# The path record of an alignment table moved from GpSimd, ScalarE and VectorE to TensorE, and the expert weights split earlier

### What is the reference?

```python
def _dtw_cost(D):
    row0 = jnp.cumsum(D[0])
    def row_step(prev_row, d_row):
        first = d_row[0] + prev_row[0]
        def col_step(left, inp):
            d_ij, up, diag = inp
            r = d_ij + jnp.minimum(jnp.minimum(up, left), diag)
            return (r, r)
        _, rest = lax.scan(col_step, first, (d_row[1:], prev_row[1:], prev_row[:-1]))
        row = jnp.concatenate([first[None], rest])
        return (row, row)
    _, rows = lax.scan(row_step, row0, D[1:])
    return jnp.concatenate([row0[None], rows], axis=0)

def _backtrack(R, T1, T2):      # T1 + T2 - 1 steps from the last cell
    ...
    choice = jnp.argmin(jnp.stack([cd, cu, cl]))      # diagonal, up, left
    ni = jnp.where(choice <= 1, i - 1, i)
    nj = jnp.where((choice == 0) | (choice == 2), j - 1, j)
...
def _align_one(small, large):
    D = _pairwise_euclidean(small, large)
    R = _dtw_cost(D)
    i_idx, j_idx, valid = _backtrack(R, T_small, T_large)
    contrib = small[i_idx] * valid[:, None].astype(small.dtype)
    return jnp.zeros((T_large, d), dtype=small.dtype).at[j_idx].add(contrib)
...
# x [4, 512, 128], ctx_1024 [4, 77, 128]
x = x + _L0_xattn_ref(_layernorm(x), ctx_1024, ctx_1024, mask, ...)   # 16 heads of 8, rms norm of q and k
x = x + _L0_ffn_ref(_layernorm(x), w_gate, w_up, w_down)             # 384 hidden, int8 weights
x = x + _L1_xattn_ref(ctx_1024, _layernorm(x))                       # the table and its path
x = x + _L1_ffn_ref(_layernorm(x), gate_w, w1, w2, w3)               # 8 experts of 256, top 2
```

### What does the change do?

GpSimd and ScalarE's third operation leave the record. For each pair of waves TensorE forms both differences in PSUM, eight f32 matmuls against the identity and its negative (`steps_between`); the two rows of a partition go to different output partitions, so that the record stands on 128 partitions. ScalarE writes the two signs as f16 (`signs`), TensorE sums the column code, the negated sign and a far value in PSUM by three f16 matmuls (`codes`), and VectorE runs one maximum scan of 128 columns over 128 partitions (`last_left`), two waves after the pair. The transposes of the record read f16 and are fewer (`ways_T`). The search for the cell where the two halves meet sums both halves in PSUM. GpSimd's constants and the filling of WS move ahead of its wait for the bias, and it makes both parts of the eight experts' weights before the norm of the first FFN.

```diff
+    FAR = 16.0 * SL
+    PAIRS = [(k, min(2, NS - k)) for k in range(0, NS, 2)]
+    VB = (5, 7)
+    DF = [1] + [(6, 4)[b % 2] for b in range(1, len(PAIRS))]
+    BESTB = 2
...
-        MM = sb("MM", [HB, NM, RW, CB])
-
-        WAY = SQ[0:HB, :].rearrange("p (a r n) -> p a r n", a=NM, r=RW)
-        AT = QN[0:HB, :].rearrange("p (a r n) -> p a r n", a=NM, r=RW)
-        FX = PT[0:HB, :, :, :].rearrange("p h c t -> p (h c t)")[:, 3 * SL:3 * SL + RW * (1 + W)].rearrange("p (r n) -> p r n", r=RW)
-        J4 = sb("J4", [HB, W])
+        MM = sb("MM", [HB, RW, NM * CB])
+
+        US, LS = (sb(n, [P, 2, 2 * CB], F16) for n in ("US", "LS"))
+        FX = sb("FX", [P, 1 + W], F16)
+        JR, JL = sb("JR", [2, W], F16), sb("JL", [2, P], F16)
+        jtmp = WS[0:2, 0, 0:W]
+        NEG, FARI, NEGF = sb("NEG", [P, P], F16), sb("FARI", [P, P], F16), sb("NEGF", [HB, HB])
+        SEL = sb("SEL", [P, 5 * NI], F16)
...
+            step.link(G.iota(jtmp[0:1, :], pattern=[[4, W]], base=0, channel_multiplier=0, allow_small_or_imprecise_dtypes=True))
+            step.link(G.memset(JR[:, :], 1.0))
+            step.link(G.tensor_copy(JR[0:1, :], jtmp[0:1, :]))
+            step.link(G.iota(jtmp[:, 0:P], pattern=[[0, P // 32], [-4 * CB, 32]], base=-int(FAR), channel_multiplier=0,
+                             allow_small_or_imprecise_dtypes=True))
+            step.link(G.tensor_copy(JL[:, :], jtmp[:, 0:P]))
+            step.link(G.memset(JL[0:1, :], 1.0))
+            step.link(G.tensor_scalar(NEG[:, :], ident[:, :], -1.0, None, ALU.mult))
+            step.link(G.tensor_scalar(FARI[:, :], ident[:, :], FAR, None, ALU.mult))
+            step.link(G.tensor_scalar(NEGF[:, :], ident[0:HB, 0:HB], -1.0, None, ALU.mult))
+
+            for n, c in enumerate((0, HB, 32, HB + 31)):
+                step.link(G.tensor_copy(SEL[:, n * NI:(n + 1) * NI], ident[:, c:c + NI]))
+            step.link(G.memset(SEL[:, 3 * NI:3 * NI + 1], 0.0))
+            G.memset(SEL[:, 4 * NI:5 * NI], 0.0).then_inc(c_path, 1)
...
+            pool.wait_ge(kb_ok, 2)
+            for r in range(RW + 1):
+                for c in range(0, 1 + W + CB, 600):
+                    step.link(G.memset(WS[:, r, c:min(c + 600, 1 + W + CB)], BIG))
+            step.link(G.memset(WS[0:1, 0, 0:1], 0.0))
+            G.memset(WS[32:33, 0, 0:1], 0.0).then_inc(ws_ok, 1)
...
-            step.link(G.memset(WS[:, :, :], BIG))
-            step.link(G.memset(WS[0:1, 0, 0:1], 0.0))
-            ins = G.memset(WS[32:33, 0, 0:1], 0.0)
-            ins.then_inc(ws_ok, 1)
-            pool.wait_ge(ws_ok, 1)
-
-            for h in range(2):
-                step.link(G.iota(J4[32 * h:32 * (h + 1), :], pattern=[[4, W]], base=0, channel_multiplier=-4 * CB,
-                                 allow_small_or_imprecise_dtypes=True))
-            step.link(G.iota(JO[:, :], pattern=[[1, QO * P]], base=0, channel_multiplier=0, allow_small_or_imprecise_dtypes=True))
-            step.link(G.tensor_scalar(JO[:, :], JO[:, :], core_c[:, 2:3], 4.0, ALU.add, ALU.mult))
-            step.link(G.tensor_scalar(JO[HP:P, :], JO[HP:P, :], -1.0, float(4 * (SL - 1)), ALU.mult, ALU.add))
-
-            step.link(G.memset(level[0:32, :], 1.0 / BIG))
-            step.link(G.memset(level[32:HB, :], -1.0 / BIG))
+            pool.wait_ge(ld_w13, 16)
+            pool.wait_ge(dpre, 16 * RW)
+            for e in range(NE):
+                step.link(G.tensor_copy(W13H[:, e, :], W13[:, e, :]))
+                G.tensor_tensor(W13L[:, e, :], W13[:, e, :], W13H[:, e, :].bitcast(F32), ALU.subtract).then_inc(w_lo, 1)
...
-            def where(k):
-                at = k * CB
-                pool.wait_ge(sign_ok, k + 1)
-                G.tensor_tensor(AT[:, k % NM, :, :], bc(J4[:, at:at + CB].unsqueeze(1), [HB, RW, CB]), AT[:, k % NM, :, :],
-                                ALU.subtract).then_inc(way_ok, 1)
-
-            for k in range(NS):
-                at = k * CB
-                if k:
-                    where(k - 1)
-                pool.wait_ge(sum_ok, k + 1)
-                if k >= NM:
-                    pool.wait_ge(f_ok, k - NM + 1)
-                G.tensor_tensor(AT[:, k % NM, :, :], WS[:, 0:RW, at + 1:at + 1 + CB], WS[:, 0:RW, at:at + CB], ALU.subtract).then_inc(
-                    up_ok, 1)
-                G.tensor_tensor(WAY[:, k % NM, :, :], WS[:, 1:RW + 1, at:at + CB], MM[:, k % NM, :, :], ALU.subtract).then_inc(along_ok, 1)
-            where(NS - 1)
-
-            pool.wait_ge(f_ok, NS)
+            pool.wait_ge(f_ok, len(PAIRS))
...
-            for e in range(NE):
-                pool.wait_ge(w_hi, e + 1)
-                G.tensor_tensor(W13L[e], W13[:, e, :], W13H[:, e, :].bitcast(F32), ALU.subtract).then_inc(w_lo, 1)
...
-            def sign(k):
-
-                act.wait_ge(up_ok, k + 1)
-                nc.scalar.activation(AT[:, k % NM, :, :], AT[:, k % NM, :, :], ACT.Sign, bias=tiny[:, :]).then_inc(sign_ok, 1)
-
-                act.wait_ge(along_ok, k + 1)
-                nc.scalar.activation(WAY[:, k % NM, :, :], WAY[:, k % NM, :, :], ACT.Sign, bias=level[:, :]).then_inc(leave_ok, 1)
-                act.wait_ge(leave_ok, k + 1)
-                nc.scalar.activation(WAY[:, k % NM, :, :], WAY[:, k % NM, :, :], ACT.Relu, scale=FAR).then_inc(left_ok, 1)
+            def signs(b):
+
+                nw = PAIRS[b][1] * CB
+                act.wait_ge(along_ok, b + 1)
+                if b >= 2:
+                    act.wait_ge(v_ps2, b - 1)
+                nc.scalar.activation(US[:, b % 2, 0:nw], PS[:, DF[b], 0:nw], ACT.Sign, bias=tiny[:, :]).then_inc(sign_ok, 1)
+                nc.scalar.activation(LS[:, b % 2, 0:nw], PS[:, DF[b], 2 * CB:2 * CB + nw], ACT.Sign, bias=level[:, :]).then_inc(left_ok, 1)
 
             def turned_round(w):
                 act.wait_ge(sum_ok, w + 1)
-                copy(RV[:, w - pf, :], WS[0:32, rf + 1, (w + 1) * CB:w * CB:-1]).then_inc(rv_ok, 1)
+                copy(RV[:, w - pf, :], WS[:, rf + 1, (w + 1) * CB:w * CB:-1]).then_inc(rv_ok, 1)
 
             for w in range(NS):
                 if w == 1:
                     act.wait_ge(c_walk, 1)
-                if w >= 1:
-                    sign(w - 1)
                 if w >= pf:
                     turned_round(w)
-                elif w >= 4 and w % 2 == 0 and w < 4 + 2 * NE:
-
-                    act.wait_ge(ld_w13, 16)
-                    copy(W13H[:, w // 2 - 2, :], W13[:, w // 2 - 2, :]).then_inc(w_hi, 1)
-                if w >= FB_W + LAG and (w - LAG) % FB_W == 0:
-                    ways_out((w - LAG) // FB_W - 1)
-            act.wait_ge(bw_ps, 1)
-            copy(BW[:, :, :], PS[0:HP, 4, 0:2 * NB].rearrange("p (b j) -> p b j", j=2)).then_inc(bw_sb, 1)
-            sign(NS - 1)
-            for n in range((NS - 1 - LAG) // FB_W, -(-NS // FB_W)):
+                if w % 2 == 0 and w >= 2:
+                    signs(w // 2 - 1)
+                if w >= FB_W + OUT_LAG and (w - OUT_LAG) % FB_W == 0:
+                    ways_out((w - OUT_LAG) // FB_W - 1)
+            signs(len(PAIRS) - 1)
+            for n in range((NS - 1 - OUT_LAG) // FB_W, -(-NS // FB_W)):
...
-            def last_left(k, r):
-
-                if k >= 0:
-                    at = k * CB
-                    dve.wait_ge(way_ok, k + 1)
-                    dve.wait_ge(left_ok, k + 1)
-                    if k:
-                        dve.wait_ge(f_ok, k)
-                    ins = V.tensor_tensor_scan(FX[:, r, 1 + at:1 + at + CB], WAY[:, k % NM, r, :], AT[:, k % NM, r, :],
-                                               FX[:, r, at:at + 1] if k else 0.0, ALU.add, ALU.min)
-                    if r == RW - 1:
-                        ins.then_inc(f_ok, 1)
+            dve.wait_ge(c_walk, 1)
+
+            def last_left(b):
+
+                at, nw = PAIRS[b][0] * CB, PAIRS[b][1] * CB
+                dve.wait_ge(v_ps2, b + 1)
+                if b:
+                    dve.wait_ge(f_ok, b)
+                V.tensor_tensor_scan(FX[:, 1 + at:1 + at + nw], PS[:, VB[b % 2], 0:nw], BS[:, 0, 0:nw],
+                                     FX[:, at:at + 1] if b else 0.0, ALU.max, ALU.max).then_inc(f_ok, 1)
 
             def wave(k):
-                at, m, b = k * CB, MM[:, k % NM, :, :], k - LAG
+                at, m = k * CB, MM[:, :, k % NM * CB:(k % NM + 1) * CB]
                 if k < OUTER:
                     dve.wait_ge(fed_ok, k + 1)
                 elif OUTER < k < FIRST:
@@ -896,7 +891,7 @@
                 elif k in CUTS:
                     dve.wait_ge(dld[CUTS.index(k)], 16)
                 if k >= NM:
-                    dve.wait_ge(way_ok, k - NM + 1)
+                    dve.wait_ge(along_ok, (k - NM) // 2 + 1)
                 for r in range(RW):
                     step.mark(V.tensor_tensor(m[:, r, :], WS[:, r, at:at + CB], WS[:, r, at + 1:at + 1 + CB], ALU.min))
                     step.wait()
@@ -907,36 +902,30 @@
```

(177 more changed lines are left out.)

22 lines of the change are left out of this document (8 added, 14 removed).

### What does the profiler show before the change?

One profiled execution on the slowest core, in us unless ns is written; L12 is line 12 of the kernel. 1 busy time (PEld: TensorE's weight loads), 2 busy tenths in 40 slices (PEclk: granted clock), 3 DMA queues, 4 the chain that ended last, 5 costly groups with the idle time before them and its releaser, 6 DMA issues.

```text
span 183.8 us, 2923 instructions; the slowest of 8 cores (181.4 to 183.8 us)
## 1 busy us (share of the span) xinstructions
PE 114.4 (62%) x932; PEld 89.9 (49%) x932; DVE 120.4 (65%) x460; ACT 72.0 (39%) x172; POOL 75.6 (41%) x167
## 2 busy tenths in 40 slices
PE   6989878979887794222232355553123336899993
PEld 2556747869764573222232245542011123389992
DVE  1576875213475378999999999975764444487553
ACT  3124532354523656766676666653000000132220
POOL 7730009970217217655666556669950000200000
PEclk9999999999999999555555555555555555699999
DMA  4888980000000001500000000000000000000000
GB/s 78 113 214 182 285 313 36 0 0 4 2 0 0 2 12 48 136 2 4 0 0 0 5 0 0 0 2 5 0 0 0 0 0 0 0 0 4 0 4 29
DMA packets 2558, 6.79 MB, mean 37 GB/s; under 512 B 512, under 2 KB 1774, under 8 KB 2286
## 3 DMA queue, kind: packets, MB, share of 16 engines
q1 hardware_dynamic: 2396, 6.34, 13.5%
q10 hardware_dynamic: 146, 0.27, 0.8%
HBM read 5.39 MB, written 1.21 MB: 36 GB/s over the span
## 4 chain that ended last, share of the span: by engine, by line
DVE 40%; PE 33%; issue 13%; ACT 6%; DMA 5%; SPq 1%; POOL 1%; POOLq 0%; DVEq 0%; ACTq 0%
PE PS L1046 30%; DVE PT L885 9%; DVE hit L943 9%; DVE MM L901 5%; DMA SM<-in_small_dram 5%; DVE WS L916 3%; DVE WS L906 2%; ACT QT L483 1%; DVE top L781 1%; PE PS L1150 1%; DVE bst L681 1%; DVE VX L730 1%; DVE XN L688 1%; DVE KB L765 1%; ACT PT L612 1%
## 5 line engine op out<-in xcount | busy, mean ns | idle before, releaser
L1046 PE MATMUL PS<-ident,PT 32*64 32x20 f32 x216 | 16.2, 266 | 23.2 <-DVE PT L885 23.2
L1046 PEld LDWEIGHTS PS<-ident,PT 32*64 32x64 f32 x216 | 14.3, 206 | 24.7 <-DVE WS L906 24.6
L1046 PE MATMUL PS<-idle 128*128 128x512 bf16 x53 | 20.8, 491 | 3.6 <-POOL idle L338 1.5
L943 DVE SCALAR_TENSOR_TENSOR hit<-JH,PS,FT 128x16 f32<-128x16 f32 x39 | 15.1, 388 | 11.8 <-PE PS L1046 11.8
L885 DVE TENSOR_TENSOR_SCAN PT<-SQ,PT,QN 64x64 f32<-64x64 f32 x52 | 21.8, 422 | 0.6 <-ACT SQ L635 0.5
L1046 PE MATMUL PS<-hs,blk 128*128 128x1 f16 x39 | 7.2, 186 | 19.3 <-DVE hit L943 19.3
L458 POOL TENSOR_TENSOR QN<-WS 64x128 f32<-64x128 f32 x27 | 10.6, 392 | 19.7 <-DVE WS L906 19.7
L906 DVE TENSOR_TENSOR_SCAN WS<-MM,WS,DP 64x64 f32<-64x64 f32 x44 | 16.6, 378 | 1.5
L412 POOL TENSOR_SCALAR std<-mv 128x2 f32<-128x2 f32 x5 | 1.2, 232 | 37.9 <-DVE mv L684 37.9
L483 ACT ACTIVATE XNT<-PS 128x256 f32<-128x256 f32 x5 | 1.9, 375 | 36.3 <-PE PS L1398 34.2
L630 ACT ACTIVATE QN<-QN,tiny 64x128 f32<-64x128 f32 x27 | 10.8, 401 | 11.6 <-POOL QN L458 11.6
(11 more groups left out here) (252 smaller groups left out, 307.3 us busy)
## 6 DMA issues: line engine op xcount, KB each, us to landing
MW<-in_moe_dram SPq DMA_DIRECT2D x1, 2048.0 KB, 14.0
MW<-in_moe_dram SPq DMA_DIRECT2D x1, 1028.0 KB, 15.7
cost_skewed<-bigs SPq DMA_DIRECT2D x2, 448.0 KB, 4.9
wi<-in_ffn_dram SPq DMA_DIRECT2D x1, 576.0 KB, 9.2
DP<-cost_skewed SPq DMA_DIRECT2D x1, 416.0 KB, 4.8
AW<-in_attn_dram ACTq DMA_DIRECT2D x1, 258.0 KB, 5.1
X<-in_x_dram SPq DMA_DIRECT2D x2, 128.0 KB, 4.1
CX<-in_ctx_dram SPq DMA_DIRECT2D x1, 243.5 KB, 5.7
```

Of the source, the lines that this page charges most:

```text
L943: V.scalar_tensor_tensor(hit[:, :, :], JH[:, :, :], came, bc(FT[:, i // RW:i // RW + NB, i % RW, i // RW].unsqueeze(2), [P, NB, 2]), ALU.i ...
L1046: return nc.tensor.matmul(o, l, r, start=start, stop=stop, **kw)
```

### How long did it take before?

| what | before |
|---|---|
| median time, 3 executions | 185.15 us |
| profiled execution: its time, span of the slowest core | 185.56 us, 183.8 us |
| busy: PE, DVE, ACT, POOL | 114.4, 120.4, 72.0, 75.6 us |
| first wave starts, last wave's second scan starts | 65.17 us, 120.14 us |
| walk back: first and last instruction on DVE (L943) | 125.71 us, 151.69 us |
| POOL adds the output bias to X (L386) | 28.03 us, waits from 11.1 us for DVE |
| POOL fills WS with BIG (L394), then column codes J (L401) | 4.58 us, 3.20 us |
| POOL's first rstd of the FFN norm (L412) | 46.42 us, after 5.77 us idle |
| PE clock granted, 60 to 70, 70 to 80, 80 to 150 us | 1.00, 0.72, 0.50 |

### What happened to the run time?

Change in run time: -1.7%.

The changed kernel takes 182.15 us (median of four executions, 181.92 to 182.43) against 185.4 us (now four executions too, 184.79 to 185.78); the ratio is 0.983, with an interval of 0.980 to 0.986. 177.3 us was forecast. The span of the slowest core fell from 183.8 to 180.7 us.

The account below looks back on a forecast made before the run. VectorE was taken to set the pace from 65 to 120 us. The terms -9 - 1 + 0.7 + 2 = -7.3 us, with half a microsecond from the first waves, led to 177.3 us, range 172.5 to 182.5.

Parts of the forecast that it names:

- The waves: In the 27 waves VectorE's pair takes 3.45 us instead of 4.14: 9 us less, plus half a microsecond from the first waves.
- The clock in the waves: In the waves TensorE, busier than before, would probably be granted the full clock again; eight f32 matmuls then take 2.1 us.
- The loss feared from the half clock: Rival in the waves: eight f32 matmuls take 4.3 us, a pair near 5, kernel about 194 us; slower given 0.07.
- the two output halves overlap: TensorE's f32 matmuls in the waves may overlap across output halves, a reason to doubt the slower case; no size given.
- Between the last wave and the walk: Between last wave and walk, eight more f32 and three f16 matmuls ahead of small chained ones cost TensorE 0.7 us.
- The walk: The walk goes about 1 us faster, as GpSimd's weight remainders, 1.23 us each, no longer run beside its first 16 rows.
- GpSimd ahead of the FFN: Before the FFN's norm, GpSimd's roundings and remainders, about 15 us, end near 48.5 us, wanted at 46.4: plus 2 us.

### Why the prediction named the right side and less than half of it came

The kernel went from 185.4 to 182.15 us, a gain of 3.2 us where nearly 8 were forecast. The gain comes from the waves, 6.5 us shorter with one record scan for two waves, and from the walk back, 5.2 us shorter, because GpSimd no longer holds it up. Two costs of about the same size make the missing part. In the last waves TensorE, at 1.2 GHz, sets the pace: the small matmuls that look for the meeting cell cost 4.4 us there and just behind, and nothing had been put down for them. And GpSimd's work ahead of the first FFN costs 5.9 us where 2 were forecast, the clock that TensorE loses while it waits counted in. That the kernel was faster at all is owed to luck in one term: had the walk given only the 1 us put down for it, the mean core would have gained nothing (an estimate: 4.0 - 4.2 us). Where no core is named, the stage figures below are means over the eight cores.

- **The waves: the pace was right, the stretch was not.** Forecast were 3.45 us for a pair of waves and 9.5 us for all. A pair took 3.28 us, better than that. But the stretch shrank by 6.5 us only. Wave 5 now comes before its costs' transfer has landed and waits 1.7 us (0.8 to 2.5). Two things meet there: the old pace would have covered most of it, and the transfer, issued 6.35 us after the first wave as before, took 3.4 us (2.6 to 4.2) where it had taken 2.5 (2.3 to 2.8); why it took longer stays open. And the last three pairs took 3.84, 4.58 and about 4.6 us. With the meeting search's small f32 matmuls left out, those pairs took 3.28 us too, the waves were 3.1 us shorter, and the kernel took 178.5 us. TensorE, at 1.2 GHz, had become the limit there. The step that failed is costing only VectorE's chain for all 27 waves, and TensorE's work by one average pair: the meeting search of the last eight waves was in neither.
- **The clock in the waves.** The prediction held that a TensorE so busy would be granted the full clock. It was not: on core 0 it was busy for 9.85 and 10.00 of 10 us from 100 to 120 us at a clock of 0.50. The Trainium skill ("TensorE: Matmul & The Clock Gate", section "What's actually happening") says that the clock follows how busy the engine was of late; these rows don't bear that out if the busy share of the profile is taken for it, and here the rows decide. The loss feared from the half clock, 194 us in all, didn't come either: eight f32 matmuls, put at 4.3 us at the half clock, took 1.71 us on core 0 at 1.2 GHz. The reason is what the prediction only held possible, that the two output halves overlap: passes for the two halves start within 10 ns of each other and take no longer than one (rows in the last section). One after the other the 16 passes would take about 3.4 us, an estimate from the 0.21 us between passes.
- **Between the last wave and the walk** 0.7 us were to be lost; it was 2.2 us (5.2 to 7.4). 1.3 us of the stretch went when the meeting search's matmuls were left out: TensorE comes out of the last wave behind with its work. The other 0.9 us fit the mechanism forecast, more matmuls in front of the small chained ones, but no run shows them by themselves.
- **The walk: right place, a fifth of its size.** It was put at 1 us and gave 5.2 (26.3 to 21.1). With only the eight subtractions put back beside the walk it took 26.6 us again, and the kernel 183.28 us. A step beside them takes 1.22 us instead of 0.53, that is, it waits for a whole GpSimd instruction; eight steps by 0.69 are 5.5 us. The prediction named GpSimd's subtractions of 1.23 us each, but laid them beside 16 steps as a slight slowdown. A step is two instructions in the trace (the operation and the read of its accumulator), and each subtraction covers one step, not two.
- **GpSimd ahead of the FFN: right place, less than half of the price.** 2 us were forecast. The norm's statistics to the norm itself grew by 3.4 us (GpSimd was done with the weights at 50.3 us on core 0, not 48.5: the constants and the fill of WS ended at 32.2 us, not 30). TensorE idled 4.5 us behind it, fell to 1.2 GHz, and the stretch to the first wave grew by another 1.7 us; with sixteen idle matmuls in that gap it kept 2.4 GHz and, on seven of the eight cores, the growth was gone while the delay stayed. With the subtractions out of the way both were gone, 5.1 us in all.
- **A cost that wasn't in the sum.** The first residual's statistics come 0.85 us later on average and 1.4 on the latest core (46.9 us against 45.5; that core also had the half clock from 14 to 21 us), because GpSimd's 1.6 us constants now run beside VectorE's preparation of the keys: a cast of 0.29 us took 1.42 and a subtraction of 0.29 took 1.65. In the kernel with only the eight subtractions put back beside the walk, moving these constants behind the FFN weights' casts brought the statistics 1.5 us earlier (183.28 to 181.06 us in all).

The sum over these, in the order of the program: 0.85 + 3.37 + 1.66 - 6.54 + 2.20 - 5.19 and -0.31 behind the walk are -3.96 us in the mean of the cores; the span of the slowest core, which makes the time and had the longest wait for wave 5's transfer (2.5 us), fell by 3.1. What stays open is how the late waves would run at the full clock, since the one fill of TensorE tried in the waves lost it there and took 186.17 us, and why wave 5's transfer is slower.

### What carries over to other kernels?

An engine that seems free isn't free of charge: before work is moved to GpSimd, look at which VectorE instructions will run beside it, since some of these wait for a whole GpSimd instruction. From this it would follow that short GpSimd instructions are cheaper neighbours than long ones; no run tried that by itself. Where an engine's pace is lifted, cost the busiest stretch of every other engine at the clock that it has now, not the average one, and look at the next transfer that the old pace covered. Work put ahead of a small operation that others wait for costs the delay and then the clock of a TensorE left idle behind it.

### What did the runs show of the hardware?

- Some VectorE instructions beside a GpSimd instruction were held until about its end: 0.29 us became 1.42 and 1.65 us beside 1.53 and 1.61 us instructions, and the walk's step of 0.53 us became 1.22 beside 1.23. Others weren't held, as these two on core 1 of the changed kernel:

```profile
10.47 1.57 POOL L389 IOTA WS<- 1x1728 f32 x1
10.77 0.28 DVE L707 TENSOR_REDUCE kss<-KSQ 77x16 f32<-77x128 f32 x1
11.71 0.29 DVE L712 TENSOR_TENSOR KN<-PS,kss 77x128 f32<-77x128 f32 x1
```

The Trainium skill ("SBUF — State Buffer", section "SBUF: two separate sides") describes a port pair that VectorE and GpSimd share as an exclusive lock held for the whole instruction; on VectorE's side it concerns instructions in a two-port mode and, beside a GpSimd instruction that reads SBUF, those with two SBUF inputs. For the held instructions the traces agree with it in size and in time.
- On core 0 the granted clock fell to 1.2 GHz at 50.0 us, within the 4.5 us that TensorE idled before the FFN, and again at 80.7 us, within the 2.9 us before wave 5. On core 3 that second idle time was only 1.25 us, and the clock fell at it all the same (79.2 us). It didn't come back in some 40 us of small f32 and f16 matmuls, 94 to 100% busy from 90 to 120 us on core 0. With two 512-column matmuls a wave added it was 1.00 for 20 us on core 1, and on four other cores it came back after a fall.
- Two f32 matmuls that use different output halves (64 rows by 64 columns of weights each) overlap. Three looks at TensorE of the changed kernel, core 0, all at 1.2 GHz: up to 99.890 us, up to 99.90 us, and passes over the whole array at 52.75 us:

```profile
99.89 0.42 PE L1035 MATMUL PS<-WS,NEGF 64*64 64x128 f32 x1
...
99.89 0.42 PE L1035 MATMUL PS<-WS,NEGF 64*64 64x128 f32 x2
...
52.75 2.13 PE L1035 MATMUL PS<-VX,PT 128*128 128x144 f32 x8
```

The second pass starts less than 10 ns after the first, and the two end together. The next two start 0.21 us later, so that groups of four passes start 0.43 us apart (99.89, 100.31 and 100.74 us) and the 16 passes of eight matmuls take 1.71 us. Over the whole array each pass had its own turn: 0.24 us a pass of 144 columns (eight in 2.13 us).
